# DLRM tower: first cycle with ids spread as float32r, moved one-hots and a table split without a PSUM copy

**Profiler page.** The page is one execution under the profiler, slowest core; times in us unless marked ns, Lnnn a source line. Parts: engine busy times, 40 slices in busy tenths (PEclk is TensorE's granted clock), DMA queues, the critical chain, the costliest instruction groups (busy, mean ns, idle before and its releaser), DMA issues.

```text
span 348.1 us, 8200 instructions
## 1 busy us (share of the span) xinstructions
PE 336.8 (97%) x3484; PEld 284.1 (82%) x3484; DVE 221.9 (64%) x158; ACT 178.5 (51%) x304; POOL 242.9 (70%) x263
## 2 busy tenths in 40 slices
PE   4999999999999999999999999999999999998996
PEld 1676778887898889888888889888888889997895
DVE  3999995799725990399814990399914991270021
ACT  4557794733546355543447346533457346555531
POOL 6777777777777777777777777777777777777000
PEclk9999999999999999999999999999999999999999
DMA  6965697565328682666327562678326552372340
GB/s 169 227 169 153 163 288 151 138 153 164 83 55 154 136 169 55 117 171 172 85 55 132 138 186 60 85 177 195 86 56 102 154 124 57 69 171 77 67 82 15
DMA packets 53981, 44.06 MB, mean 127 GB/s; under 512 B 39810, under 2 KB 43983, under 8 KB 53945
## 3 DMA queue, kind: packets, MB, share of 16 engines
q1 hardware_dynamic: 43993, 26.52, 31.9%
q0 software_dynamic: 8192, 16.79, 21.2%
q10 hardware_dynamic: 1760, 0.22, 0.4%
HBM read 36.43 MB, written 7.09 MB: 125 GB/s over the span
## 4 chain that ended last, share of the span: by engine, by line
PE 92%; DMA 4%; SPq 2%; ACT 1%; DVE 0%; issue 0%; DVEq 0%
PE emb_ps L549 23%; PE emb_ps L551 22%; PE gram_ps L577 16%; PE mlp_ps L594 11%; PE emb_ps L560 8%; PE mlp_ps L603 7%; PE mlp_ps L648 2%; DMA z<-products 1%; DMA gram<-tbl_rows 1%; DMA products<-gram 1%; PE emb_ps L621 1%; SPq L356 1%; PE mlp_ps L632 1%; PE gram_ps L632 0%; SPq L395 0%; PE gram_ps L621 0%
## 5 line engine op out<-in xcount | busy, mean ns | idle before, releaser
L523 POOL DMA_INDIRECT rows<-tbl_rows,idx x256 | 242.0, 945 | 78.9 <-issue 73.7
L715 DVE TENSOR_TENSOR onehot<-ids_b,row_id 125x2048 fp32r<-125x2048 int32 x72 | 158.9, 2280 | 32.8 <-PE emb_ps L551 29.0
L549 PE MATMUL emb_ps<-onehot,table_hi 125*128 125x512 f32 (+1 forms) x400 | 148.4, 380 | 3.3 <-DVE table_lo L731 2.2
L551 PE MATMUL emb_ps<-onehot,table_lo 125*128 125x512 f32 (+1 forms) x400 | 143.7, 368 | 0.0
L549 PEld LDWEIGHTS emb_ps<-onehot,table_hi 125*128 125x128 f32 x400 | 76.5, 191 | 21.3 <-DVE table_lo L731 3.8
L551 PEld LDWEIGHTS emb_ps<-onehot,table_lo 125*128 125x128 f32 x400 | 76.6, 191 | 10.9
L577 PEld LDWEIGHTS gram_ps<-emb 128*54 128x54 f32 x2048 | 53.5, 130 | 4.5 <-issue 3.2
L795 ACT COPY held<-emb_ps 128x256 f32<-128x256 f32 x38 | 14.2, 373 | 83.3 <-PE emb_ps L551 80.7
L577 PE MATMUL gram_ps<-emb 128*54 128x54 f32 x2048 | 55.6, 214 | 0.8 <-ACT emb L815 0.7
L747 DVE TENSOR_TENSOR mlp_ps<-mlp_ps,rows 128x256 f32<-128x256 f32 x14 | 6.1, 433 | 76.7 <-PE mlp_ps L603 76.7
L826 ACT COPY gram<-gram_ps 118x432 f32<-118x432 f32 x64 | 33.2, 519 | 38.3 <-PE gram_ps L577 38.3
(11 more groups left out here) (42 smaller groups left out, 99.4 us busy)
## 6 DMA issues: line engine op xcount, KB each, us to landing
ids_b<-ids_onehot SPq DMA_DIRECT2D x33, 256.0 KB, 5.6
products<-gram SPq DMA_DIRECT2D x28, 216.0 KB
gram<-tbl_rows SPq DMA_DIRECT2D x9, 480.0 KB
rows<-tbl_rows,idx POOLq DMA_INDIRECT x256, 3.1
z<-products SPq DMA_DIRECT2D x14, 126.0 KB
h<-tbl_rows SPq DMA_DIRECT2D x2, 480.0 KB
z<-products SPq DMA_DIRECT2D x7, 112.0 KB
w_sb<-w SPq DMA_DIRECT2D x1, 768.0 KB, 7.1
```

Of the source, the lines that this page charges most:

```text
L523: pool.indirect_dma_start(out=rows[:, t, f, :], out_offset=None, in_=gathered_tables[f], in_offset=bass.IndirectOffsetOnAxis(ap=idx[:, p, ...
L549: nc.tensor.matmul(ps[:, 0:width], table_hi[0:ROWS, k, j, :], columns[:, c, :], start=j == 0, stop=False)
L551: last = nc.tensor.matmul(ps[:, 0:width], table_lo[0:ROWS, k, j, :], columns[:, c, :], start=False, stop=j == ROWS_PER - 1)
L715: nc.vector.tensor_tensor(onehot[0:ROWS, seq % ONEHOT_RING, :].rearrange("p (j b) -> p j b", b=width), *operands, ALU.is_equal).then_inc(o ...
```

**Timings so far.**

| engine | busy, us | share of the span |
|---|---|---|
| TensorE matmul (PE) | 336.8 | 97% |
| TensorE weight load (PEld) | 284.1 | 82% |
| GpSimd (POOL) | 242.9 | 70% |
| VectorE (DVE) | 221.9 | 64% |
| ScalarE (ACT) | 178.5 | 51% |

**Computes.**

```python
e = jnp.stack([tbl_0[ids[:, 0]], ..., tbl_26[ids[:, 26]]], axis=1)      # (2048, 27, 128)
interactions = jnp.einsum('bnd,bmd->bnm', e, e)
z = interactions[:, i, j]                     # i, j = triu_indices(27, k=1): 351 values
h = jnp.concatenate([z, dense_ctx], axis=1)   # (2048, 367)
h = jnp.maximum(h @ W_top1 + b_top1, 0.0)     # 367 -> 512
h = jnp.maximum(h @ W_top2 + b_top2, 0.0)     # 512 -> 256
y = h @ W_top3                                # 256 -> 1
```

**Change tried.**

- The ids are cast to float32r, into the unused place of the last `table_lo`, and the identity column that spreads them is taken from `picks`, a float32r copy of the identity's corner that ScalarE makes. The spread goes over 128 partitions instead of 125.
- VectorE clears parts of the two gram banks at the start. Before, the banks had been written first by the copies of the tables.
- Both pieces of the first table's one-hot are made before that table is split; before, the second was made behind the split.
- A table is split by one subtraction of 1024 values a partition with both inputs in SBUF. Before, ScalarE copied `table_hi` into two PSUM banks (`show_table`), and two subtractions of 512 values read it there.
- The spread of the rows `b2` and `w3` runs after the tenth lookup instead of after the eleventh, and VectorE waits for its copy before cycle 2 instead of before cycle 1.

```diff
...
         first_ids_i = rows23[0:NO, :, :].rearrange("k p b -> k (p b)").bitcast(I32)
-        first_ids = z[0:NO, 0:2, :].rearrange("k p b -> k (p b)")
+        first_ids = table_lo[0:NO, NO - 1, 0:2 * PAIR // DIM, :].rearrange("k j d -> k (j d)")
+        picks = sb("picks", [NO, NO], F32R)
...
         spread_ps = mlp_ps
+        rows_ps = spread_ps[(NO - 2) % len(spread_ps)]
         row_ps = row_id[0:1, P:2 * P]
...
-        HALF_TABLE = part // GRAM_BANKS
-
         idx_loaded = [sem(f"idx_loaded{i}") for i in range(2)]
...
         ids_first_f = sem("ids_first_f")
+        picks_placed = sem("picks_placed")
         ids_spread = sem("ids_spread")
...
         table_rounded = sem("table_rounded")
-        table_shown = sem("table_shown")
         table_split = sem("table_split")
...
         emb_taken = sem("emb_taken")
+        banks_cleared = sem("banks_cleared")
         gram_full = sem("gram_full")
...
-                    sp.wait_ge(table_split, (n - STAGES + 1) * GRAM_BANKS)
+                    sp.wait_ge(table_split, n - STAGES + 1)
                 table = onehot_tables[n].rearrange("(p j) d -> p (j d)", j=ROWS_PER)
...
                 if i < NO:
-                    pe.wait_ge(table_split, (k + 1) * GRAM_BANKS)
+                    pe.wait_ge(table_split, k + 1)
                 chunks = ROWS_PER // pairs
...
                         c0 = n * HID2 + m * P
-                        last = nc.tensor.matmul(mlp_ps[0][:, c0:c0 + P], column[:, m:m + 1].broadcast_to([P, P]),
+                        last = nc.tensor.matmul(rows_ps[:, c0:c0 + P], column[:, m:m + 1].broadcast_to([P, P]),
                                                 ident[:], start=True, stop=True)
...
                 width = LOOKUP_LIST[k][3] * PAIR
-                nc.tensor.matmul(spread_ps[k % len(spread_ps)][0:ROWS, 0:width],
-                                 ident[0:NO, k:k + 1].broadcast_to([NO, ROWS]), first_ids[:, 0:width],
+                nc.tensor.matmul(spread_ps[k % len(spread_ps)][:, 0:width],
+                                 picks[:, k:k + 1].broadcast_to([NO, P]), first_ids[:, 0:width],
                                  start=True, stop=True).then_inc(ids_spread, 1)
-            pe.wait_ge(ident_steps, 3)
+            pe.wait_ge(banks_cleared, GRAM_BANKS)
+            pe.wait_ge(picks_placed, 1)
             pe.wait_ge(ids_first_f, 1)
...
                         spread_ids(i + len(spread_ps))
+                    elif i == NO - 2:
+
+                        spread_rows()
                 if p > 0:
...
                             gram_products(p, 0)
-                if p == 0:
-                    spread_rows()
                 if p < LAST:
...
+            for ps in gram_ps:
+                nc.vector.memset(ps[0:GRAM_PART, 0:GROUPS_A_BANK * GRAM_COLS], 0.0).then_inc(banks_cleared, 1)
             dve.wait_ge(ids_first, 16)
...
             for n in range(NO):
-                make_onehot(n, 0)
+                parts = LOOKUP_LIST[n][3]
+                first = parts if n == 0 else 1
+                for part in range(first):
+                    make_onehot(n, part)
                 dve.wait_ge(table_loaded[n], 16 * len(TABLE_PARTS))
-                for i in range(GRAM_BANKS):
-
-                    dve.wait_ge(table_shown, n * GRAM_BANKS + i + 1)
-                    c0 = i * HALF_TABLE
-                    nc.vector.tensor_tensor(
-                        table_lo[0:ROWS, n, :, :].rearrange("p j d -> p (j d)")[:, c0:c0 + HALF_TABLE],
-                        stages[n % STAGES][:, c0:c0 + HALF_TABLE], gram_ps[i][0:ROWS, 0:HALF_TABLE],
-                        ALU.subtract).then_inc(table_split, 1)
-                for part in range(1, LOOKUP_LIST[n][3]):
+                dve.wait_ge(table_rounded, n + 1)
+                nc.vector.tensor_tensor(
+                    table_lo[0:ROWS, n, :, :].rearrange("p j d -> p (j d)"), stages[n % STAGES],
+                    table_hi[0:ROWS, n, :, :].rearrange("p j d -> p (j d)").bitcast(F32),
+                    ALU.subtract).then_inc(table_split, 1)
+                for part in range(first, parts):
                     make_onehot(n, part)
...
-            dve.wait_ge(rows_placed, 1)
             for p in range(1, PAIRS):
...
                     make_onehot(i, part)
+                if p == 2:
+                    dve.wait_ge(rows_placed, 1)
                 if p >= 2:
...
                 nc.scalar.copy(rounded, stages[n % STAGES]).then_inc(table_rounded, 1)
-
-            def show_table(n):
-                rounded = table_hi[0:ROWS, n, :, :].rearrange("p j d -> p (j d)")
-
-                act.wait_ge(table_rounded, n + 1)
-                for i in range(GRAM_BANKS):
-                    if n > 0:
-
-                        act.wait_ge(table_split, (n - 1) * GRAM_BANKS + i + 1)
-                    c0 = i * HALF_TABLE
-                    nc.scalar.copy(gram_ps[i][0:ROWS, 0:HALF_TABLE], rounded[:, c0:c0 + HALF_TABLE].bitcast(F32)
-                                   ).then_inc(table_shown, 1)
...
+            act.wait_ge(ident_steps, 3)
+            nc.scalar.copy(picks[:, :], ident[0:NO, 0:NO]).then_inc(picks_placed, 1)
             ahead = EMB_BANKS + 1
...
                 round_table(n)
-                if n < 2:
-                    show_table(n)
             for p in range(PAIRS):
...
                     take_lookup(i)
-                    if i + 2 < NO:
-                        show_table(i + 2)
+                    if i == NO - 2:
+
+                        act.wait_ge(rows_spread, 1)
+                        nc.scalar.copy(rows23[:, :, :].rearrange("p n h -> p (n h)"), rows_ps[:, :]
+                                       ).then_inc(rows_placed, 1)
                     if i + ahead < NO:
...
-                    act.wait_ge(rows_spread, 1)
-                    nc.scalar.copy(rows23[:, :, :].rearrange("p n h -> p (n h)"), mlp_ps[0][:, :]
-                                   ).then_inc(rows_placed, 1)
-                if p == 0:
-
-                    act.wait_ge(table_split, NO * GRAM_BANKS)
+                    act.wait_ge(table_split, NO)
                 if p < LAST:
```

**After the run.** New time over old: 1.0219, so slower.

The changed kernel takes 357.63 us (median of ten runs, 355.15 to 358.4) against 349.47 us for the kernel before (349.05 to 350.52). The ratio is 1.0219, with a 95% interval of 1.0196 to 1.0243: it is slower by some 8 us, against a forecast of 1.1 us faster. The profiled execution took 358.8 us with a span of 355.8 us, against 349.92 and 348.1 us; so the trace shows an execution 0.4 us above the highest of the ten.

A forecast was written before the change was run, and what follows sets the result against it. The prediction took TensorE to bound the kernel as a whole, but VectorE the first cycle. Gains of 0.5 + 0.6 + 0.1 = 1.2 us gave a forecast of 348.4 us, range 346.8 to 350.3 us.

The forecast's parts named there:

- only what shortens VectorE's chain in the first cycle, or what follows it, moves the end: First cycle: VectorE is busy almost without a break from 9.27 to 54.53 us; TensorE's cheaper spreads mostly turn into waiting.
- First one-hot 1.3 us earlier, most of it lost again: Kernel start: first one-hot at 4.3 us, but first lookup only at about 9.9 instead of 9.41 us; 0.5 us gained.
- the fifth piece of one-hot: First cycle, after the first lookup ends near 16.4 us: starts at about 16.8 instead of 17.31 us, 0.5 us gained.
- A split moves VectorE on by 1.13 instead of 1.20 us: First cycle, nine splits behind the fifth piece: one double-length subtraction replaces a pair, 0.6 us gained in all.
- ScalarE's last copy: First cycle's end: row spread (0.9 us) leaves TensorE's path, but products wait some 0.75 us for this copy; 0.1 us gained.
- The sum of 1.2 us gained: Whole kernel: 0.5 us at the start, 0.6 from the splits, 0.1 at the first cycle's end; later cycles shift along.
- the 0.6 us that the forecast gave them without the splits: First cycle: the terms of 0.5 us at the start and 0.1 us at the end, leaving out the splits' own term.
- The way to the other side: Eleven SBUF subtractions and GpSimd's gathers hinder each other, 0.5 us each, about 354 us; slower by over 0.3%: chance 0.15.
- the price: Cost put on subtractions and gathers hindering each other: eleven times some 0.5 us, 5.5 us, giving about 354 us.

**Why the prediction was wrong.**

**The main cause.** The subtraction that reads both its inputs in SBUF holds each gather that GpSimd starts under it, by 0.2 to 0.84 us. The eleven holds of the first cycle make 7.4 us, and the last gather of the kernel starts 7.2 us later than before. The changed kernel with only this part put back took 348.18 us, against 357.63 us with it, and 349.34 us before. The kernel before with only this part changed took 355.3 us. The page "SBUF — State Buffer" of the Trainium skill, section "Who interferes with whom", states that a VectorE instruction with two SBUF inputs contends with a GpSimd instruction that reads SBUF; the lengthened gathers (1.78 us instead of 0.945) agree, if a gather, which takes its row numbers from the tile `idx` in SBUF, counts as one.

**The cause of the cost, and the step that failed.** The prediction said that only what shortens VectorE's chain in the first cycle, or what follows it, moves the end, and it gave the hindering of the gathers nothing in its sum. This step failed: VectorE's chain got 1.5 us shorter and the kernel 8 us slower, as the end hangs on GpSimd too. The prediction did not ask how much room GpSimd has. It has almost none. 256 gathers at 0.945 us with 0.30 us between them make 319 us from 2.8 us on, and that leads to the last one, which began at 321.58 us, with rows that were wanted at 326.99 us. The share of 70% on the page hides it, since the 0.30 us of issue count as idle; of the 78.9 us of idle time 73.7 are issue. Slack ahead of the last turn was 2.57 us, so a delay of 7.21 us was 4.64 us too much. Against the changed kernel with the split put back the last gather started 7.3 us later and the last turn 6.5 us later, and the turn and the last products took 2.7 us more at the lower clock: 9.3 of the 9.45 us between the two. A delay of 5.45 us put on GpSimd in the fourth cycle of the kernel before, with nothing else changed, still stood at 5.23 us at the last gather and made it 3.75 us slower.

**First one-hot 1.3 us earlier, most of it lost again.** This held: it started at 4.30 us (5.62 before), and the first lookup at 9.98 us where 9.9 was forecast. The loss was smaller than forecast, though. From 14.28 us on the lookup's matmuls of 512 columns began 0.23 us apart instead of 0.43 (before, from 15.75 us on), so it ended at 15.83 us and not at 16.4, and the fifth piece of one-hot started at 16.28 us, 1.0 us earlier than before and not 0.5.

**A split moves VectorE on by 1.13 instead of 1.20 us.** This held: 8.71 to 9.84 us. VectorE's own subtractions weren't slowed by GpSimd; all eleven took 1.22 us. The last of them started 1.5 us earlier than before, and the products then waited 0.75 us for ScalarE's last copy, as forecast.

**The sum of 1.2 us gained.** With the split left as it was, the other parts of the change do gain 1.2 us (348.18 against 349.34 us, ratio 0.9968, 0.9946 to 0.999). That is more than the 0.6 us that the forecast gave them without the splits. In its trace the first products come 0.9 us earlier than before (56.79 against 57.67 us). It has the copies of held lookups 0.5 us earlier than before from the second cycle to the seventh (264.68 against 265.19 us), near the forecast; the last turn is 1.9 us earlier, as the kernel before had waited 1.2 us for a load of products in the last cycle and this one doesn't. Why it doesn't was not tried.

**The way to the other side.** The prediction named it: subtractions and gathers hinder each other by 0.5 us each, 5.5 us in all, some 354 us, with a small chance. The mechanism was right. Three things were missed. The mean hold is 0.68 us (7.4 / 11), since at the end of the first cycle, with 3.33 us from split to split, every second gather begins 0.26 us behind the start of a subtraction and is held 0.84 us. And TensorE, after waiting 2.94 us for the last rows, went on at the lower clock (granted 0.50 from 332 to 338 us, that is 1.2 GHz), which added 0.48 us to the turn and 2.24 us to the last products. The third went the other way: the price took nothing off for the slack ahead of the last turn. That it came within 4 us of the 357.63 us is in part luck. The chance was too low because I judged GpSimd by its busy share.

**The wait in the first cycle.** One of the gathers behind the holds also landed late there, 7.7 us after its start, and TensorE, after waiting 2.48 us for it, went on at a granted clock of 0.50 from 56 to 58 us; the first products came 2.3 us later than before. Why this landing was so slow was not tried. It isn't added to the loss: the last cycle waits for GpSimd anyway. With the split alone changed the first products came at 61.27 us, 1.3 us later still than in the changed kernel (59.99 us), and the last turn only 0.58 us later, with the last gather.

**What to carry to other kernels.**

An engine with nothing but issue time between its instructions is full, whatever its busy share says; multiply its count by its pace and see how far from the end its last result is wanted. Before moving an operand of a VectorE instruction from PSUM to SBUF, ask whether GpSimd gathers at the same time; a copy through PSUM by an engine with room can be what keeps the two apart. A change that bundles several parts is worth taking apart: here one part cost some 9 us, and the others gained 1 us.

**What the runs showed of the hardware.**

- A gather is held only if it begins under the subtraction. It is then held from 0.12 us behind its start until the subtraction's end: that of 12.30 us, from 12.42 to 13.26, is 0.84 us; that of 24.57, from 24.69 to 25.24, is 0.55 us (1.49 less 0.94 measured); that of 8.02 in the kernel with the split alone, from 8.14 to 9.17, is 1.03 us (1.96 less 0.94, so 1.02, measured).
- A gather already under way isn't held, and doesn't hold: the subtraction of 24.02 us began under the gather of 23.32 to 24.26, which took 0.94 us, and took its 1.22 us all the same. Five of the eleven subtractions began so. The section "Who interferes with whom" of the Trainium skill's page "SBUF — State Buffer" has the one that issues first block the other; that a running gather blocks the subtraction is not what these traces show.
- A one-hot of the first cycle, 2.28 us long with one input in SBUF and one in PSUM, holds no gather: those that begin under it take 0.94 or 0.95 us. Nor do the same subtractions with one input in PSUM: the eleven gathers that begin under them in the kernel before take 0.94 or 0.95 us. So it is the second input in SBUF and not the length that does it.
- TensorE's granted clock fell to 0.50 (1.2 GHz) behind a wait of 2.94 us in front of the last turn, in the changed kernel, and to 0.53 on average from 334 to 336 us behind one of 2.11 us, in the kernel with the split alone. It stayed at 1.00 (2.4 GHz) behind one of 2.44 us, in the kernel with GpSimd's delay. So the length of that one wait doesn't tell whether it falls, and runs of one kernel can differ for it. Of the four runs with GpSimd's delay three took 352.98 to 353.15 us at a mean granted clock of 1.00, and one 356.32 us at 0.989. That the clock is also what spreads the runs of the changed kernel (355.15 to 358.4 us) was not shown: its runs all lie at 0.985 to 0.99, the shortest at 0.985.
